# Gate products taken before the normalisation, and the expert count taken before the rank

**Profile.** How to read it: one execution, slowest core, us unless ns; L and a number is a source line. 1 busy time by engine, 2 the same in 40 slices (tenths; PEclk the granted TensorE clock), 3 DMA queues, 4 the chain that set the end, 5 groups by cost and what they waited for, 6 DMA issues and landing times.

```text
span 133.5 us, 2762 instructions
## 1 busy us (share of the span) xinstructions
PE 116.5 (87%) x983; PEld 76.6 (57%) x983; DVE 66.8 (50%) x249; ACT 56.4 (42%) x175; POOL 26.6 (20%) x66
## 2 busy tenths in 40 slices
PE   4997999699599898799897999859999999999680
PEld 4955645289564377754396778742635536346640
DVE  0356685743848863659746827688832040040013
ACT  4019396603648905459708677010330501303140
POOL 5001919970000000000000000407473011020000
PEclk9999999999999999999999999999999999999999
DMA  2999999999999999992000160001788997308001
GB/s 73 416 332 402 376 414 422 413 413 425 427 420 408 425 427 425 410 425 86 0 0 0 53 188 2 0 0 42 228 324 260 390 373 243 118 0 282 37 0 39
DMA packets 7708, 32.42 MB, mean 243 GB/s; under 512 B 905, under 2 KB 3217, under 8 KB 4881
## 3 DMA queue, kind: packets, MB, share of 16 engines
q1 hardware_dynamic: 6160, 24.13, 45.8%
q0 software_dynamic: 1248, 7.60, 16.0%
q10 hardware_dynamic: 288, 0.54, 1.1%
HBM read 32.14 MB, written 0.13 MB: 242 GB/s over the span
## 4 chain that ended last, share of the span: by engine, by line
PE 44%; ACT 16%; DVE 13%; DMA 11%; issue 9%; SPq 2%; POOL 2%; DVEq 0%; POOLq 0%
ACT attn L560 11%; PE scores_ps L884 9%; DMA ctx_t<-in_ctx_turned 7%; PE gates_ps L911 5%; PE gates_ps L664 5%; DMA gw_area<-in_w,w_row 4%; PE scores_ps L689 4%; PE bank L705 3%; PE gates_ps L725 3%; PE bank L664 2%; PE bank L725 2%; ACT rh_nn L576 2%; PE bank L672 2%; DVE neg_max L1033 2%; PE scores_ps L897 1%
## 5 line engine op out<-in xcount | busy, mean ns | idle before, releaser
L560 ACT ACTIVATE attn<-scores_ps,neg_max,r_ctx 128x64 f32<-128x64 f32 x48 | 18.6, 418 | 7.3 <-DVE neg_max L1035 7.3
L884 PE MATMUL scores_ps<-w1w,aw 128*32 128x512 f32 (+1 forms) x96 | 15.6, 596 | 0.7 <-ACT aw L621 0.5
L705 PE MATMUL bank<-ctx_area,attn 128*64 128x257 f32 x96 | 13.8, 396 | 2.4 <-DVE attn L1043 2.2
L911 PE MATMUL gates_ps<-w1w,attn 128*32 128x256 f32 (+1 forms) x192 | 15.2, 379 | 0.0
L1269 DVE TENSOR_TENSOR gw_area<-scores_ps,ctx_t 128x512 f32<-128x512 f32 x8 | 5.5, 691 | 14.6 <-PE scores_ps L884 14.5
L689 PE MATMUL scores_ps<-ctx_t,aw 128*64 128x256 f32 x96 | 12.6, 389 | 0.3 <-DVE aw L1023 0.2
L486 POOL TENSOR_TENSOR ctx_t<-euler,ctx_t 128x8 f32<-128x8 f32 x1 | 1.7, 1658 | 55.8 <-DVE ctx_t L1198 55.8
L911 PEld LDWEIGHTS gates_ps<-w1w,attn 128*32 128x32 f32 x192 | 8.1, 110 | 5.4 <-issue 1.8
L560 ACT ACTIVATION_READ_ACCUMULATOR attn<-scores_ps,neg_max,r_ctx 128x1 f32 x48 | 10.5, 218 | 0.0
L815 PE MATMUL scores_ps<-ident,ones 128*128 128x128 f32 x76 | 10.1, 281 | 0.0
L705 PEld LDWEIGHTS bank<-ctx_area,attn 128*64 128x64 f32 x96 | 5.3, 135 | 8.3 <-DVE attn L1043 5.2
(11 more groups left out here) (226 smaller groups left out, 225.3 us busy)
## 6 DMA issues: line engine op xcount, KB each, us to landing
w1w<-in_w SPq DMA_DIRECT2D x16, 1024.0 KB, 25.9
ctx_area<-in_ctx SPq DMA_DIRECT2D x4, 512.0 KB, 9.2
ctx_t<-in_ctx_turned SPq DMA_DIRECT2D x4, 512.0 KB, 9.1
gw_area<-in_gru_w SPq DMA_DIRECT2D x2, 768.0 KB, 8.2
ctx_t<-in_b SPq DMA_DIRECT2D x6, 128.0 KB, 2.8
aw<-in_attn_w ACTq DMA_DIRECT2D x1, 512.0 KB, 4.5
rowv<-in_rows SPq DMA_DIRECT2D x1, 260.0 KB, 10.3
aw<-in_attn_w SPq DMA_DIRECT2D x1, 256.0 KB, 4.8
```

What stands on the lines that cost most here:

```text
L560: last = act.activation(attn[:, t, b, :], s_turned(g)[:, t - g * GT, b, :], ACT.Exp, bias=neg_max[:, t, b:b + 1], scale=r_ctx[:, t, b:b + ...
L705: last = pe.matmul(u_ps[b * K:(b + 1) * K, :], attn[:, t, b, :], ctx_n[:, b, t, :], start=(t == 0), stop=(t == MT - 1), skip_group_check=True)
L884: last = pe.matmul(h_ps[n][l * CAP:(l + 1) * CAP, :], xg[:, c, o:o + CAP], weights(q, l, False, slice(c * FF + n * 512, c * FF + (n + 1) * ...
L911: last = pe.matmul(y_ps[q % 2][l * CAP:(l + 1) * CAP, :], h_t[:, f * P + l * CAP:f * P + (l + 1) * CAP], weights(q, l, True, slice(f * D, ...
```

**Old kernel.**

| what | value |
|---|---|
| time, median of 3 executions | 135.4 us (135.35 to 135.49) |
| time of the profiled execution | 135.47 us |
| its span in the trace | 133.5 us |
| busy share PE / DVE / ACT / POOL | 87% / 50% / 42% / 20% |
| granted TensorE clock, mean | 0.998 |
| L840 transposes of `xn`, two | 0.33 us each, starts 82.44 and 82.69 |
| L568 activation of a 128x128 tile out of PSUM | 364 ns mean of 6 |
| L844 gate products, four instructions | 0.64 us from 83.15 |
| L924 rank matmul on the chain | 0.39 us from 84.96 |
| L815 fill matmuls after L823 | 18 instructions, 2.27 us from 77.09 |
| L830 mixing matmuls | start 79.52, after the exponential of L603 |
| L851 first gather | starts 88.67 |

**Reference program.**

```python
x = x + _L0_attn_ref(_layernorm(x))                    # x2 in the kernel
x = x + _L0_ffn_ref(_layernorm(x), Wg, bg, W1, b1, W2, b2, gamma, beta)

def _layernorm(x, eps=1e-05):
    m = mean(x); v = var(x)
    return (x - m) / sqrt(v + eps)

def _L0_ffn_ref(x, ...):
    xf = x.reshape(-1, d)
    logits = xf @ Wg + bg
    w = softmax(logits)
    top_w, top_idx = top_k(w, 2)
    top_w = top_w / (top_w.sum() + EPS_GATE)
    cw = zeros((T, 8)).at[arange(T)[:, None], top_idx].add(top_w)
    for e in range(8):
        h = gelu(xf @ W1[e] + b1[e])
        out = out + cw[:, e:e + 1] * (h @ W2[e] + b2[e])
    ...
```

**Patch.** The transposes now take `x2` itself, so they do not wait for mean and root. Of the two copies out of PSUM one moves from VectorE to ScalarE, ahead of the square root there. The gate weights' column sums come from a new matmul with ones in place of one fill matmul, and VectorE computes logits = (x2 Wg - mean * sums) * root + bias. The full normalised `xn` is formed later, behind `routed`. The count matmul goes ahead of the rank matmul and has a semaphore of its own; a second rank accumulation starts from each expert's first slot, which drops the last addition to `slot_of`. One comparison of the counts with a table of 216 limits replaces a comparison of 24 and a product of 216.

```diff
@@ scalar
             act.activation(mixw[:, :], mixw[:, :], ACT.Exp, accum_out=row_sum[:, 0:1]).then_inc(mix_exp, 1)
+            act.wait_ge(x_t, 3)
+            act.activation(xf_t[:, 1, :], xf_ps[1], ACT.Copy).then_inc(xf_act, 1)
             deviation(3)
@@ tensor
-            keep_clock(9)
+            pe.wait_ge(cols_in, 16)
+            for c in range(C):
+                last = pe.matmul(column_sums, ones[:, :], colv[:, WG + c * E:WG + (c + 1) * E],
+                                 start=(c == 0), stop=(c == C - 1))
+            last.then_inc(sums_ready, 1)
+            keep_clock(8)
             pe.wait_ge(x1n_ready, 1)
             pe.wait_ge(mix_exp, 1)
...
-            pe.wait_ge(rows_in, 16)
-            pe.matmul(gate_ps, ident[:, :], rowv[:, R_BG:R_BG + E], start=True, stop=False,
-                      skip_group_check=True)
-            keep_clock(8)
-
+            pe.wait_ge(x2_ready, 1)
             for c in range(C):
-                pe.wait_ge(ln_ready, c + 2)
-                pe.transpose(xf_ps[c], xn[:, c * P:(c + 1) * P], ident[:, :]).then_inc(x_t, 1)
+                pe.transpose(xf_ps[c], x2[:, c * P:(c + 1) * P], ident[:, :]).then_inc(x_t, 1)
             keep_clock(1)
-            for c in range(C):
-                pe.wait_ge(xf_ready, c + 1)
+            for c, copied in enumerate((xf_vec, xf_act)):
+                pe.wait_ge(copied, 1)
                 last = pe.matmul(gate_ps, xf_t[:, c, :], colv[:, WG + c * E:WG + (c + 1) * E],
-                                 start=False, stop=(c == C - 1), skip_group_check=True)
+                                 start=(c == 0), stop=(c == C - 1))
...
+            pe.wait_ge(route_consts, 15)
+            pe.matmul(home_rank_ps, ident[:, :], home_at[:, :], start=True, stop=False, skip_group_check=True)
             keep_clock(2)
             pe.wait_ge(chosen_ready, 1)
-            pe.wait_ge(route_consts, 15)
-            pe.matmul(rank_ps, ahead[:, :], routed[:, :], start=True, stop=True, skip_group_check=True)
-            pe.matmul(count_ps, ones[:, :], routed[:, :], start=False, stop=True, skip_group_check=True)\
-              .then_inc(counted, 1)
+            pe.matmul(count_ps, ones[:, :], routed[:, :], start=True, stop=True).then_inc(counted, 1)
+            pe.matmul(rank_ps, ahead[:, :], routed[:, :], start=False, stop=True, skip_group_check=True)
+            pe.matmul(home_rank_ps, ahead[:, :], routed[:, :], start=False, stop=True, skip_group_check=True)\
+              .then_inc(ranked, 1)
             keep_clock(9)
@@ vector
             layernorm_stats(x2[:, :])
+            dve.wait_ge(x_t, 2)
+            dve.tensor_copy(xf_t[:, 0, :], xf_ps[0]).then_inc(xf_vec, 1)
+            dve.wait_ge(sums_ready, 1)
+            dve.wait_ge(var_ready, 3)
+            step(dve.tensor_scalar(mean_part[:, :], column_sums, mv[:, 0:1], None, ALU.mult))
+
+            dve.wait_ge(gate_raw, 1)
+            step(dve.tensor_tensor(logits[:, :], gate_ps, mean_part[:, :], ALU.subtract))
             layernorm_scale(3)
-            for c in range(C):
-                chunk = slice(c * P, (c + 1) * P)
-                layernorm(xn[:, chunk], x2[:, chunk]).then_inc(ln_ready, 1)
-            for c in range(C):
-                dve.wait_ge(x_t, c + 2)
-                dve.tensor_copy(xf_t[:, c, :], xf_ps[c]).then_inc(xf_ready, 1)
-
-
-            dve.wait_ge(gate_raw, 1)
-            step(dve.max(top[:, :], gate_ps))
-            step(dve.max_index(gix[:, :], top[:, :], gate_ps))
+            dve.wait_ge(rows_in, 16)
+            step(dve.scalar_tensor_tensor(out=logits[:, :], in0=logits[:, :], scalar=rstd[:, 0:1],
+                                          in1=rowv[:, R_BG:R_BG + E], op0=ALU.mult, op1=ALU.add))
+            step(dve.max(top[:, :], logits[:, :]))
+            step(dve.max_index(gix[:, :], top[:, :], logits[:, :]))
...
             dve.tensor_tensor(routed[:, :], chosen[:, 0, :], chosen[:, 1, :], ALU.add).then_inc(chosen_ready, 1)
-            dve.tensor_scalar(gl[:, :], gate_ps, top[:, 0:1], None, ALU.subtract).then_inc(gate_ready, 1)
+            layernorm(xn[:, :], x2[:, :]).then_inc(ln_ready, 1)
+            dve.tensor_scalar(gl[:, :], logits[:, :], top[:, 0:1], None, ALU.subtract).then_inc(gate_ready, 1)
...
-            step(dve.tensor_tensor(over[:, :].rearrange("p (e k) -> p e k", k=3),
-                                   count_ps.unsqueeze(2).to_broadcast([P, E, 3]),
-                                   limits[:, :].rearrange("p (e k) -> p e k", k=3), ALU.is_gt))
-            step(dve.tensor_tensor(over_before[:, :].rearrange("p (e k) -> p e k", k=3 * E),
-                                   over[:, :].unsqueeze(1).to_broadcast([P, E + 1, 3 * E]),
-                                   earlier[:, :].rearrange("p (e k) -> p e k", k=3 * E), ALU.mult))
+            step(dve.tensor_tensor(over_before[:, :].rearrange("p (a e k) -> p a e k", e=E, k=3),
+                                   count_ps.unsqueeze(1).unsqueeze(3).to_broadcast([P, E + 1, E, 3]),
+                                   limits[:, :].rearrange("p (a e k) -> p a e k", e=E, k=3), ALU.is_gt))
...
+            dve.wait_ge(ranked, 1)
             step(dve.scalar_tensor_tensor(out=place[:, :], in0=rank_ps, scalar=float(CAP), in1=spill_shift[:, :],
                                           op0=ALU.is_ge, op1=ALU.mult))
-            step(dve.tensor_tensor(place[:, :], place[:, :], rank_ps, ALU.add))
+            step(dve.tensor_tensor(place[:, :], place[:, :], home_rank_ps, ALU.add))
...
-            step(dve.scalar_tensor_tensor(out=slot_of[:, :], in0=gixf[:, 0:2], scalar=float(CAP), in1=slot_of[:, :],
-                                          op0=ALU.mult, op1=ALU.add))
```

More of the change, by code:

```diff
@@ L184, in perceiver_layer @@
         gl = later([P, E])
+        logits = later([P, E])
+        mean_part = later([P, E])
         g8 = later([P, 8])
@@ L200, in perceiver_layer @@
         routed = later([P, E])
-        over = later([P, 3 * E])
         over_before = later([P, (E + 1) * 3 * E])
@@ L216, in perceiver_layer @@
         expert_at = sb("expert_at", [P, ROUNDS * LANES])
-        limits = sb("limits", [P, 3 * E])
-        earlier = sb("earlier", [P, (E + 1) * 3 * E])
+        limits = sb("limits", [P, (E + 1) * 3 * E])
+        home_at = sb("home_at", [P, E])
         tile_no = sb("tile_no", [P, E * E])
@@ L314, in perceiver_layer @@
         mixed = sem("mixed")
-        xf_ready = sem("xf_ready")
+        x2_ready, xf_vec, xf_act, sums_ready, ranked = (
+            sem("x2_ready"), sem("xf_vec"), sem("xf_act"), sem("sums_ready"), sem("ranked"))
         gate_raw, gate_ready, gate_exp, cw_ready, cw_turned, cw_t_ready = (
@@ L337, in perceiver_layer @@
         gate_ps = bank[5][:, 0:E]
-        rank_ps, count_ps = bank[6][:, 0:E], bank[6][:, E:2 * E]
+        column_sums = bank[2][:, 0:E]
+        count_ps = bank[6][:, 0:E]
+        rank_ps, home_rank_ps = bank[7][:, 0:E], bank[7][:, E:2 * E]
         xg_ps = [bank[i][:, 0:C * P] for i in (4, 2, 3, 7)]
@@ L467, in _ @@
             count(part_no[:, :], [[1, 1]], partition=1).then_inc(route_consts, 1)
-            count(limits[:, :], [[0, E], [CAP, 3]], base=CAP).then_inc(route_consts, 1)
+            count(home_at[:, :], [[CAP, E]]).then_inc(route_consts, 1)
+            count(limits[:, :], [[0, (E + 1) * E], [CAP, 3]], base=CAP).then_inc(pool_step, 1)
             count(tile_no[:, :], [[1, E], [0, E]]).then_inc(route_consts, 1)
@@ L472, in _ @@
             pool.memset(own_lane[:, :], 1.0).then_inc(pool_step, 1)
-            pool.memset(earlier[:, :], 1.0).then_inc(pool_step, 1)
             pool.wait_ge(pool_step, 10)
@@ L476, in _ @@
                                pattern=[[1, P]], channel_multiplier=-1).then_inc(route_consts, 1)
-            pool.affine_select(out=earlier[:, :], in_=earlier[:, :], compare_op=ALU.is_ge, fill=0.0, base=-1,
+            pool.affine_select(out=limits[:, :], in_=limits[:, :], compare_op=ALU.is_ge, fill=float(4 * T), base=-1,
                                pattern=[[1, E + 1], [-1, E], [0, 3]], channel_multiplier=0).then_inc(route_consts, 1)
@@ L919, in combine_round @@
                           skip_group_check=True).then_inc(combined_done, 1)
+            pe.wait_ge(route_consts, 15)
+            pe.matmul(home_rank_ps, ident[:, :], home_at[:, :], start=True, stop=False, skip_group_check=True)
             keep_clock(2)
             pe.wait_ge(chosen_ready, 1)
-            pe.wait_ge(route_consts, 15)
-            pe.matmul(rank_ps, ahead[:, :], routed[:, :], start=True, stop=True, skip_group_check=True)
-            pe.matmul(count_ps, ones[:, :], routed[:, :], start=False, stop=True, skip_group_check=True)\
-              .then_inc(counted, 1)
+            pe.matmul(count_ps, ones[:, :], routed[:, :], start=True, stop=True).then_inc(counted, 1)
+            pe.matmul(rank_ps, ahead[:, :], routed[:, :], start=False, stop=True, skip_group_check=True)
```

(23 more changed lines are left out.)

**Effect.** The edit cost 0.76% of the run time.

| kernel | median | executions | ratio to the kernel before | mean granted clock |
|---|---|---|---|---|
| before | 135.27 us | 20 (134.74 to 135.79) | | 0.998 in the profile |
| changed | 136.46 us | 20 (135.18 to 137.30) | 1.0076 (95%: 1.0057 to 1.0095) | 0.975 in the profile |

It also scatters more, 2.1 us from the lowest to the highest execution against 1.05 us, and falls into two groups. Six executions have a mean granted clock of 0.983 to 0.987 and take 135.18 to 135.90 us; fourteen have 0.971 to 0.975 and take 136.26 to 137.30 us. The profiled execution, 137.18 us with a span of 135.4 us, is one of the second group.

A forecast was written before the change was run, and what follows sets the result against it. The prediction took the serial chain from x2 to the first gather as the bound, with ScalarE limiting the gate part. Its terms, 0.1 + 0.65 - 0.1, gave about 0.65 us saved and 134.7 us, range 133.9 to 135.1.

The forecast's parts named there:

- the chain from the sum to the first gather: From x2 to the first gather: one serial chain of small operations, so savings there should reach the end nearly whole.
- the table load: On ScalarE, the 1.28 us load for the square root, expected behind the copy, ending at 83.0, with the root at 83.3.
- the gate part: From x2 to the start of the maximum: start near 83.75 instead of 83.83, bringing only about 0.1 us.
- another 0.7 us: Case in which the table load still lands ahead of the copy: gate part gains another 0.7 us, time 134.0 us.
- the routing part: Counts, comparison and last addition up to the gather: a plain sum, entered as 0.65 us saved.
- The counts: In routing, the counts come one matmul pair earlier, saving 0.24 us.
- the normalisation: Full normalisation behind the routed tile, about 0.45 us with the small subtraction, mostly in the wait for counts; costs perhaps 0.05 us.
- the one comparison for two operations: In routing, one comparison of 216 elements replaces two operations, saving 0.2 us.
- the dropped addition: At the end of routing, the last addition goes, saving 0.2 us.
- The column sums: On TensorE, they make the filling about 0.25 us longer, just reaching the mixing matmuls; cost up to 0.05 us.
- the strongest way to the other side: TensorE, idle about 1.7 us ahead of the counts, gets a lower clock in part of the first expert round; near 136.5 us.
- all ways to the slower side: Whole kernel slower than before: chance 0.05, against 0.88 for faster and 0.07 for within 0.2%.

**Why the prediction was wrong.**

The main cause of the measured outcome is the granted clock of TensorE. The change takes eight fill matmuls away from behind the mixing matmuls, and pulls the gate products forward, so that TensorE stands idle for 1.81 us ahead of the expert counts instead of 0.61 us. The clock then falls from 1.00 to 0.50 (2.4 to 1.2 GHz) from 84.8 to 91.6 us of the profiled execution. Nine further fill matmuls, queued between the rank and the first gather, take 4.04 us instead of some 2.2 us, and the gather, whose one-hot matrix was ready at 88.26 us, starts at 90.52 us. With two fill matmuls put back ahead of the transposes and six more ahead of the counts, and all else of the change kept, the kernel took 134.34 us against 134.93 us of the kernel before: the whole loss was the clock. The reverse holds too: the old kernel with only its eight fill matmuls removed was 1.2% slower (interval 0.5% to 1.8%; median 136.95 us against 134.93 us).

Point by point:

- **That the chain from the sum to the first gather is serial, and a gain there reaches the end: held.** With the clock kept up, the first expert product ended 0.61 us earlier counted from the sum `x2`, and the kernel was 0.45% faster (0.28% to 0.61%), which is 0.6 us.
- **That the table load lands behind the copy on ScalarE, so that the gate part brings only 0.1 us: held.** The copy ran at 81.47, the load at 81.76, the root at 83.06 us, and the first maximum (VectorE's search for the highest logits) came 3.47 us behind `x2` against 3.52 us before: 0.05 us. The forecast for it was 0.1 us. With both copies on VectorE and the fill in place the maximum came at 2.78 us and the kernel took 133.80 us against 134.98 us, so the forecast that this part had another 0.7 us to give was about the right size: the maximum came 0.69 us earlier, and the gain on the kernel before grew from 0.6 to 1.2 us.
- **That the routing part brings 0.65 us less up to 0.1 us: about right.** With the clock kept up the gather came 0.62 us earlier counted from `x2`, of which 0.05 us belongs to the gate part and 0.57 us to routing. The counts reached VectorE's comparison 0.24 us earlier, with no price left for the normalisation (forecast 0.24 less 0.05); the one comparison for two operations brought 0.21 us and the dropped addition 0.20 us (forecast 0.2 each). About 0.09 us went back between the one-hot matrix and the gather, which is not in the forecast. The column sums cost 0.01 us: `x2` started 1.30 us behind the exponential where it had been 1.29 us. The sum of the prediction, 134.7 us or 0.65 us under the kernel before, was what the change does at an unchanged clock.
- **That the clock would hold, so that the sum needs no term for it: this is the step that failed.** The prediction saw the idle 1.7 us ahead of the counts, named the fall of the clock as the strongest way to the other side, gave 136.5 us for it, and then weighed all ways to the slower side at one chance in twenty. The measured median is 136.46 us, and not one of twenty executions had a mean clock above 0.987. The sum put the removed fill at nothing and gave no reason. The fill was off the chain of waits only as long as it did its work. Measured, the loss of the clock cost about 1.8 us: with the fill put back the kernel was 0.6 us faster than before, without it 1.2 us slower.
- **Where a low clock is paid: wrong in place.** The prediction put it in the first expert round. Nearly all of it was paid ahead of that round: of the 2.33 us by which the gather came late against the kernel with both fills put back, some 0.2 us lie in the count and what follows it, and the rest in the nine fill matmuls, which were harmless at the high clock and became the longest item of the stretch. That the 136.5 us given for this way met the median so closely is in part luck. Shortening that fill does not help by itself: with four fill matmuls instead of nine the gather started early, but in the profiled execution the first expert product ran at the low clock, 6.17 us instead of 4.95 us, and the kernel was 0.8% slower than before all the same.

The Trainium skill says in "TensorE: Matmul & The Clock Gate", section "What's actually happening", that the low clock is the default state and that activity releases it. The traces agree: a stretch that holds no change shows 0.50 or 1.00, and values between are means of a stretch with a change in it, and put-back activity alone restored 1.00. The same section says that the monitor runs freely and does not start with the kernel, so that the point of a change varies between runs. That the point varies agrees with the executions: the changed kernel has one group at mean clocks of 0.983 to 0.987 and one at 0.971 to 0.975, from the same instructions. No run here shows what sets the point.

The Trainium skill says in "ScalarE: Activation LUTs", section "Step-by-step: what each stage is for", that the compiler places a table load right before an activation whose set of functions is not the loaded one. The trace agrees: here the load stood at 81.76 us, between the copy and the root, and took 1.28 us.

**What to carry to other kernels.**

Work that only fills TensorE is off the chain of waits by design; before it is removed, or before the chain beside it is shortened, compare TensorE's idle time and busy share in that stretch with what they become, and refill what opens. When a small step moves to ScalarE, look at what stands behind it there: a table load that ran in idle time moves behind the new step, and onto the chain. Where fill is queued ahead of real work, reckon with its length at the low clock too, here 4.04 us instead of some 2.2 us. The remedy that worked was to keep the clock up; less of that fill, four matmuls instead of nine, left the kernel at 136.3 us against 134.93 us.

**What the runs showed of the hardware that was not expected.**

- In no traced run was TensorE idle for more than 2 us at a time in this stretch, and the clock fell all the same. In the changed kernel it fell about 1.6 us into an idle time of 1.8 us (83.2 to 84.8 us); with four fill matmuls instead of nine behind the rank at about 83.0 us, some 0.4 us into the same idle time; with two fill matmuls put back ahead of the transposes only at about 86.3 us, when TensorE was busy again. In the old kernel without its eight fill matmuls the longest idle time, 1.96 us, ended at 82.24 us, and the clock fell at 84.4 us.
- Once fallen the clock stayed low for long although TensorE had work again: in the changed kernel it was busy nearly without a break from 85.0 us and the clock rose at 91.6 us; with four fill matmuls behind the rank, busy from 84.4 us but for 0.5 us at 89 us, it rose at 93.3 us.
- A table load of 1.28 us cost the chain nothing ahead of a wait and about 0.7 us behind a copy of 0.28 us.
